# Eight-core attention + mixture-of-experts kernel: the roots of two layernorms taken by GpSimd's power function

## The chip, the cores and the metric

The kernel runs on the eight cores of one Trainium2 chip, one sequence of the batch on each core; nothing is exchanged between them. The metric is the device time of the slowest core, in microseconds (us). The program is about 140 us long, so one tenth of a microsecond is 0.07%.

## What is computed

`x` has shape (8, 256, 256): a batch of eight sequences of 256 tokens with 256 channels. Cut to what matters here:

```python
def _layernorm(x, eps=1e-05):
    m, v = mean(x), var(x)                      # over the 256 channels
    return (x - m) / sqrt(v + eps)

x = _layernorm(x + attn_a(x))                   # layer A: 16 heads of 16, 4 kv heads, window of 128 + sink of 4
def ffn(x):                                     # layer B
    h = x + attn_b(layernorm(x) * w1 + b1)      # 16 heads of 128, rotary positions, causal
    return h + moe(layernorm(h) * w2 + b2)      # 4 experts of 256 -> 256 -> 256, top 2 weighted
x = _layernorm(x + ffn(x))                      # the last rows
```

Every layernorm needs `(variance + 1e-5) ** -0.5` for each token. The change is about how that number is had in two places: for `h` of the second tile of tokens, and for the last rows.

## The kernel before

The 256 tokens of a core are two tiles of 128, tile 0 and tile 1; a token is a partition. Everything stays in the core's own memory between the layers. The instruction stream of each engine is written out by hand, and semaphores order the engines. TensorE (`pe`) does the matmuls, ScalarE (`act`) exponentials, gelu and copies, VectorE (`dve`) maxima, rotary products and layernorm arithmetic, GpSimd (`pool`) splits, rotary sums and normalisations, SyncE (`sp`) the transfers.

The stages, in order of time:

1. Layer A's attention. Meanwhile 32 chunks of layer B's weights (`stage0` to `stage7`, 128 x 512 each) arrive. ScalarE writes each chunk's rounded high part to `w_hi`, and GpSimd then subtracts it to give `w_lo` (`split_low(c)`, line 414, chunk `c` of 24). A matmul of layer B is three passes over high and low parts (lines 125 to 127).
2. Layer B's attention in a software pipeline over steps `s`. At step `s`, VectorE runs `row_inverse(s - 1)` (line 756), `max_job(s)` (line 750), `split_ot_low(s - 4)` (line 760) and `rope(s + 4)` (line 739, four products), and TensorE scores, transposes, weighs and projects the queries and keys of head `s + 5`. The projection of head `h` needs `rope(h - 2)` to have emptied its bank: `qk_bank` for even heads, `v_bank` for odd ones.
3. The end. For tile 1, `add_attention(1)` (line 767) gives `h`; ten `layernorm_h` steps on VectorE (lines 155 to 165) give `xn`; TensorE's `transpose_h(1)` (line 1090) waits for them, and the router (`gate`, line 1223) and the experts (lines 1237, 1268 and 1280) follow. `mix_last` (line 864) adds the last experts' weighted output to tile 1, `layernorm_last` (lines 874 to 884) normalises it, and SyncE stores it.

`layernorm_stage` takes its root from an integer guess and four polynomial steps (lines 143 and 134 to 139), all on 128 x 1 operands. `layernorm_last` takes ScalarE's Sqrt (line 654), a reciprocal and one correcting step. GpSimd does stages 4 to 9 of the last layernorm of tile 0 (`O_POOL_FROM`) and the sums `add_x` (line 445).

Of the kernel before, what the change touches and what calls it, by code (L numbers as in the profile page):

```python
# [19 lines left out]
ALU = mybir.AluOpType  # L20
# [3 lines left out]
P = 128  # L24
# [89 lines left out]

LN_COUNT, LNX_COUNT = 10, 8

LNO_COUNT = 8

O_POOL_FROM = 4
N_ROUTE, R_SHIFTED, R_GAP = 15, 1, 12  # L120
# [50 lines left out]
def build(nc, x, xt_in, w_a_in, w_out_a, consts_in_, w_b, w_moe, cols_in_, rows_in_, be2_in_, out):  # L171
    with ExitStack() as ctx:
        def sb(name, shape, dt=F32):
            return ctx.enter_context(nc.sbuf_tensor(name, shape, dt))
# [4 lines left out]
        def sem(name):  # L179
            return ctx.enter_context(nc.semaphore(name))  # L180
# [7 lines left out]
        def in_arena(where, name, pattern=None, **sizes):  # L188
# [49 lines left out]
              for i, n in enumerate("aho") for t in range(TT)}  # L238
# [68 lines left out]
        hb_done, xh_done, bias_done, comb_psum, comb_done, bias_psum, bias_added, stored, dve_passed = (  # L307
            sem(n) for n in ("hb_done", "xh_done", "bias_done", "comb_psum", "comb_done", "bias_psum", "bias_added",
                             "stored", "dve_passed"))
        comb_zeroed, eps_done, half_down, half_mixed, last_ln, last_sqrt = (  # L310
            sem(n) for n in ("comb_zeroed", "eps_done", "half_down", "half_mixed", "last_ln", "last_sqrt"))

        be2_rows, comb_rows = stage[3][:, 0:C], stage[4][:, 0:P]
        last_stats, last_root = sb("last_stats", [P, 2, 6]), sb("last_root", [P, 5])

        x_view = x.rearrange("(t p) c -> p t c", p=P)
        out_view = out.rearrange("(t p) c -> p t c", p=P)  # L320
# [48 lines left out]
        with nc.Block() as block:  # L369
# [40 lines left out]
            @block.gpsimd  # L410
            def _(pool):
                def split_low(c):
                    pool.wait_ge(w_hi_act, c + 1)
                    pool.tensor_tensor(w_lo[:, region(c)], stage[c % NSTAGE][:, :], w_hi[:, region(c)].bitcast(F32),  # L414
                                       ALU.subtract).then_inc(w_lo_done, 1)

                def split_out_low(h):

                    pool.wait_ge(w_hi_act, O_AT + h + 1)
                    w = out_region(h)  # L420
                    pool.tensor_tensor(w_lo[:, w], head_out_weights(h), w_hi[:, w].bitcast(F32), ALU.subtract)\  # L421
                        .then_inc(w_lo_done, 1)

                def normalise(j):

                    i, n = j % NPROBS_B, P * (JOBS[j][0] + 1)
                    pool.wait_ge(inv_b, j + 1)
                    pool.tensor_tensor(probs_b[:, i, 0:n], probs_b[:, i, 0:n],  # L428
                                       row_inv_b[:, i:i + 1].broadcast_to([P, n]), ALU.mult).then_inc(probs_pool, 1)

                def rotate(p):

                    pool.wait_ge(rope_done, ROPES * (p + 1))
                    if p >= NROT:
                        pool.wait_ge(scores_b, 2 * (p - NROT + 1))
                    for x, op in enumerate((ALU.subtract, ALU.add)):
                        a, b = (qk_ring[:, p % NROT, 2 * x + i] for i in range(2))
                        pool.tensor_tensor(q0_rot[p % NROT][:, x, :], a[:, 0:P], b[:, 0:P], op)
                        ins = pool.tensor_tensor(rot[:, p, x, :], a[:, P:2 * T], b[:, P:2 * T], op)  # L439
                    ins.then_inc(rot_done, 1)  # L440

                def add_x(tile):

                    pool.wait_ge(h_done, tile + 1)
                    pool.tensor_tensor(zp[:, tile, :], xs[:, tile, :], h_sb[:, tile, :], ALU.add).then_inc(xh_done, 1)

                pool.memset(max_a, 0.0).then_inc(zeroed_a, 1)
                pool.memset(v_a, 0.0).then_inc(zeroed_a, 1)
                for c in range(O_AT):
                    split_low(c)  # L450
                for s in range(-LEAD_ADD, NJ + LAG_NORM):
                    if s - LAG_NORM >= H:
                        normalise(s - LAG_NORM)
                    if s % 2 == 0 and s + LEAD_ADD < H:
                        rotate((s + LEAD_ADD) // 2)
                    if 0 <= s - O_SPLIT_AT < H:
                        split_out_low(s - O_SPLIT_AT)
                    if s == H_AT + 1:
                        add_x(0)
                pool.memset(comb_rows, 0.0).then_inc(comb_zeroed, 1)  # L460
                pool.memset(last_root[:, 4:5], 4.0 * EPS).then_inc(eps_done, 1)
                add_x(1)
                for n in range(O_POOL_FROM, LN_COUNT):
                    layernorm_stage(pool, n, 0, mix[:, 0, :], mix[:, 0, :], ln["o", 0], ln_done["o"], dve_passed)

            @block.scalar
            def _(act):
# [178 lines left out]
                for e in (2, 3):  # L646
# [1 line left out]
                act.wait_ge(comb_zeroed, 1)  # L648
                act.wait_ge(comb_psum, 1)
                act.activation(comb_rows[0:E, :], y_bank[0][0:E, 0:P], ACT.Copy).then_inc(comb_done, 1)  # L650
                act.activation(warm[:, 1:2], warm[:, 0:1], ACT.Sqrt)
                act.wait_ge(eps_done, 1)
                act.wait_ge(last_ln, 3)
                act.activation(last_root[:, 0:1], ln["o", 1][1][:, 1:2], ACT.Sqrt, bias=last_root[:, 4:5], scale=4.0)\
                   .then_inc(last_sqrt, 1)

            @block.vector
            def _(dve):
# [209 lines left out]

                def layernorm_last():


                    mv, (u, neg, w, y) = ln["o", 1][1], (last_root[:, i:i + 1] for i in range(4))
                    dve.wait_ge(last_ln, 2)
                    dve.bn_aggr(mv, last_stats[:, :, :]).then_inc(last_ln, 1)
                    dve.wait_ge(last_ln, 3)
                    dve.tensor_scalar(neg, mv[:, 1:2], -4.0, -4.0 * EPS, ALU.mult, ALU.add).then_inc(last_ln, 1)
                    dve.wait_ge(last_sqrt, 1)
                    dve.reciprocal(u, u).then_inc(last_ln, 1)
                    dve.wait_ge(last_ln, 5)
                    dve.tensor_scalar(w, u, u, neg, ALU.mult, ALU.mult).then_inc(last_ln, 1)  # L880
                    dve.wait_ge(last_ln, 6)
                    dve.tensor_scalar(y, w, 3.0, u, ALU.add, ALU.mult).then_inc(last_ln, 1)
                    dve.wait_ge(last_ln, 7)
                    dve.tensor_scalar(mix[:, 1, :], mix[:, 1, :], mv[:, 0:1], y, ALU.subtract, ALU.mult).then_inc(last_ln, 1)

                def add_biases():

# [47 lines left out]
                for s in range(-LEAD_ROPE, NJ + LAG_SPLIT):  # L935
                    def tail(k):

                        n = STAGES_PER_STEP * (s - LN_H_AT) + k
                        if 0 <= n < LN_COUNT:
                            layernorm_h(0, n)  # L940
                        n = STAGES_PER_STEP * (s - X1_AT) + k
                        if 0 <= n < TT * LNX_COUNT:
                            layernorm_x1(n // LNX_COUNT, n % LNX_COUNT)
                        n = STAGES_PER_STEP * (s - ROUTE_AT) + k - ROUTE_OFFSET
                        if 0 <= n < N_ROUTE - 1:
                            route_step(0, n)
                        if s == TILT_AT + 1 and k == STAGES_PER_STEP - 1:
                            route_step(0, N_ROUTE - 1)

                    tail(0)  # L950
                    if 0 <= s - LAG_NORM < NJ:
                        row_inverse(s - LAG_NORM)
                    tail(1)
                    if s == 0:
                        rope(LEAD_ROPE)
                    if 0 <= s < NJ:
                        max_job(s)
                    tail(2)
                    if 0 <= s - LAG_SPLIT < NJ:
                        split_ot_low(s - LAG_SPLIT)  # L960
                    if s != 0 and s + LEAD_ROPE < H:
                        rope(s + LEAD_ROPE)
                    if s == HB_AT:
                        add_bo()
                    if s == H_AT:
                        add_attention(0)
                    if s == H2T_AT:
                        affine(0, "ln2", h2t_bank[0], h2t_psum, h2t_dve)
                    tail(3)
                    if 0 <= s - BIAS_AT < E:  # L970
                        expert_bias(s - BIAS_AT)
                add_attention(1)
                for n in range(LN_COUNT):
                    layernorm_h(1, n)

                mix_expert(0, 0)
                affine(1, "ln2", h2t_bank[1], h2t_psum, h2t_dve)
# [18 lines left out]
            def _(pe):  # L996
# [208 lines left out]
                        .then_inc(o_proj, 1)  # L1205

                def transpose_h(tile):
                    pe.wait_ge(ln_done["h"], LN_COUNT * (tile + 1))

                    if tile:  # L1210
                        pe.wait_ge(pt_done_b, NJ)
                        pe.wait_ge(units_done, 2 * KC)
                    else:
                        pe.wait_ge(rope_done, ROPES * HPAIRS)
                        pe.wait_ge(v_done, TT * VBLOCKS)
                    transpose_tile(xn[:, tile, :], [b[:, 0:P] for b in h2t_bank[tile]], h2t_psum)
# [253 lines left out]
```

## Time and profile before

| what | value |
|---|---|
| time before, median of three runs (lowest to highest) | 141.16 us (140.22 to 150.13) |
| time of the profiled execution | 139.38 us |
| its span, first to last instruction of the slowest core | 137.6 us |
| spans of the eight cores | 136.5 to 137.6 us |
| granted TensorE clock, mean of each core | 0.990 to 0.999 |
| TensorE busy with matmuls | 128.5 us, 93% of the span |
| VectorE / ScalarE / GpSimd busy | 67% / 62% / 58% |

The profiled execution's own time is 1.8 us over its span; the rest of a run lies before the first and after the last instruction. The eight cores run the same program and end within 1.1 us of each other. The shares of busy time are averages over stages with different limits, so the reading below goes by stretches of the timeline.

### The profile page before, as it was taken

Reading aid. Unit: us, or ns where it says so; the run is one execution under the profiler, and the core shown is the slowest. Engines: PE = TensorE matmul, PEld = TensorE weight load, DVE = VectorE, ACT = ScalarE, POOL = GpSimd, SP = SyncE. Lnnn points to the kernel's source line nnn. Section 1 sums busy time; section 2 is a strip of 40 time slices with the busy share of each in tenths; the row PEclk is TensorE's granted clock in tenths of the full one; section 3 lists DMA queues with packets and bytes.
Section 4 is the critical chain, followed back from the end, with each engine's and each line's share of the span. In section 5 each row is a group of like instructions: output and inputs, shape, how many; then the busy total and the mean of one; then the engine's idle time right before and its main releaser. Section 6 shows DMA issues by size and latency. Waiting matters only on the chain.

```text
span 137.6 us, 2979 instructions; the slowest of 8 cores (136.5 to 137.6 us)
## 1 busy us (share of the span) xinstructions
PE 128.5 (93%) x939; PEld 103.7 (75%) x939; DVE 91.5 (67%) x347; ACT 85.6 (62%) x255; POOL 79.4 (58%) x104
## 2 busy tenths in 40 slices
PE   5999999997999999999999998999999999999950
PEld 2589654433879989898999886678889888979840
DVE  1066692149665778987977944788974377687783
ACT  4165808888786215665845769767774478886820
POOL 4029993139999997999797794233543134010250
PEclk9999999999999999999999999999999999999999
DMA  3999989823777730000000003993000000000011
GB/s 79 221 264 310 229 232 284 275 79 77 198 198 206 217 104 5 0 0 2 0 5 0 2 0 98 252 341 155 0 5 0 2 0 5 2 0 0 0 42 39
DMA packets 6911, 13.51 MB, mean 98 GB/s; under 512 B 880, under 2 KB 2032, under 8 KB 6640
## 3 DMA queue, kind: packets, MB, share of 16 engines
q1 hardware_dynamic: 6608, 13.06, 33.8%
q10 hardware_dynamic: 288, 0.26, 0.8%
q8 instruction: 8, 0.13, 0.4%
q14 instruction: 7, 0.06, 0.2%
HBM read 13.05 MB, written 0.26 MB: 97 GB/s over the span
## 4 chain that ended last, share of the span: by engine, by line
PE 80%; DVE 9%; issue 4%; ACT 3%; POOL 2%; DVEq 0%; ACTq 0%; POOLq 0%
PE s_bank L1162 9%; PE t_bank L1173 5%; PE qk_bank L125 3%; PE y_bank L126 3%; PE y_bank L125 3%; PE y_bank L127 3%; PE o_bank L1192 3%; PE v_bank L125 3%; PE y_bank L1192 3%; PE s_bank L1286 3%; PE v_bank L1237 3%; PE v_bank L126 3%; PE v_bank L127 3%; PE qk_bank L126 3%; PE qk_bank L127 3%
## 5 line engine op out<-in xcount | busy, mean ns | idle before, releaser
L414 POOL TENSOR_TENSOR w_lo<-stage,w_hi 128x512 fp32r<-128x512 f32 x24 | 30.0, 1284 | 15.1 <-ACT w_hi L473 15.1
L544 ACT ACTIVATE pt_b<-t_bank 128x128 f32<-128x128 f32 (+1 forms) x32 | 10.6, 330 | 19.3 <-PE t_bank L1173 19.2
L428 POOL TENSOR_TENSOR arena<-arena,rows_b 128x256 f32<-128x256 f32 x16 | 10.0, 623 | 18.9 <-DVE rows_b L756 18.9
L521 ACT ACTIVATE arena<-arena,rows_b 128x128 f32<-128x128 f32 (+1 forms) x32 | 14.4, 449 | 4.0 <-DVE rows_b L750 3.9
L750 DVE CUSTOM_DVE_ANT_0 arena<-s_bank,consts 128x128 f32<-128x128 f32 (+1 forms) x32 | 11.3, 353 | 7.7 <-issue 4.6
L439 POOL TENSOR_TENSOR rot<-qk_ring 128x384 f32<-128x384 f32 x16 | 16.2, 1011 | 0.0
L739 DVE SCALAR_TENSOR_TENSOR qk_ring<-qk_bank,cols,consts 128x256 f32<-128x256 f32 x32 | 13.2, 476 | 3.5 <-PE qk_bank L127 3.5
L421 POOL TENSOR_TENSOR w_lo<-stage,w_hi 128x256 fp32r<-128x256 f32 x16 | 11.7, 735 | 5.4 <-ACT w_hi L480 5.3
L473 ACT ACTIVATE w_hi<-stage 128x512 fp32r<-128x512 f32 x24 | 14.0, 632 | 0.5 <-DMA stage<-w_b_dram 0.4
L739 DVE SCALAR_TENSOR_TENSOR qk_ring<-v_bank,cols,consts 128x256 f32<-128x256 f32 x32 | 13.2, 475 | 0.0
L1173 PE MATMUL t_bank<-consts,arena 128*128 128x128 f32 x48 | 11.5, 294 | 0.6 <-ACT arena L528 0.5
L125 PE MATMUL y_bank<-w_hi,ot_halves 128*128 128x256 f32 x32 | 11.1, 348 | 0.0
L125 PE MATMUL v_bank<-ht_hi,w_lo 128*128 128x256 f32 x32 | 9.4, 295 | 0.2 <-POOL w_lo L421 0.2
L125 PE MATMUL qk_bank<-ht_hi,w_lo 128*128 128x256 f32 x32 | 9.3, 291 | 0.2 <-DVE qk_ring L739 0.2
L1173 PEld LDWEIGHTS t_bank<-consts,arena 128*128 128x128 f32 x48 | 5.7, 140 | 5.0 <-issue 2.8
L1162 PE MATMUL s_bank<-rot 64*128 64x256 f32 x64 | 9.1, 401 | 0.3 <-DVE rows_b L750 0.2
L126 PE MATMUL y_bank<-w_lo,ot_halves 128*128 128x256 f32 x32 | 9.0, 281 | 0.0
L127 PE MATMUL y_bank<-w_hi,ot_halves 128*128 128x256 f32 x32 | 9.0, 280 | 0.0
L127 PE MATMUL v_bank<-ht_hi,w_hi 128*128 128x256 f32 x32 | 8.9, 280 | 0.0
L126 PE MATMUL v_bank<-ht_lo,w_hi 128*128 128x256 f32 x32 | 8.9, 279 | 0.0
L126 PE MATMUL qk_bank<-ht_lo,w_hi 128*128 128x256 f32 x32 | 8.9, 277 | 0.0
L127 PE MATMUL qk_bank<-ht_hi,w_hi 128*128 128x256 f32 x32 | 8.9, 277 | 0.0
(298 smaller groups left out, 385.1 us busy)
## 6 DMA issues: line engine op xcount, KB each, us to landing
stage<-w_b_dram SPq DMA_DIRECT2D x32, 256.0 KB, 4.1
arena<-w_moe_dram SPq DMA_DIRECT2D x2, 1024.0 KB, 10.7
qk_ring<-rows_dram SPq DMA_DIRECT2D x1, 640.0 KB, 6.0
consts<-consts_dram SPq DMA_DIRECT2D x1, 392.0 KB, 7.2
arena<-w_a_dram SPq DMA_DIRECT2D x2, 144.0 KB, 4.8
arena<-xt_dram SPq DMA_DIRECT2D x1, 256.0 KB, 4.3
xs<-x_dram SPq DMA_DIRECT2D x1, 256.0 KB, 6.7
arena<-w_out_a_dram SPq DMA_DIRECT2D x1, 256.0 KB, 6.9
```

Of the source, the lines that this page charges most:

```text
L125: pe.matmul(out, lhs_lo, rhs_hi, start=start, stop=False, skip_group_check=True)
L126: pe.matmul(out, lhs_hi, rhs_lo, start=False, stop=False, skip_group_check=True)
L127: return pe.matmul(out, lhs_hi, rhs_hi, start=False, stop=stop, skip_group_check=True)
L414: pool.tensor_tensor(w_lo[:, region(c)], stage[c % NSTAGE][:, :], w_hi[:, region(c)].bitcast(F32), ALU.subtract).then_inc(w_lo_done, 1)
L421: pool.tensor_tensor(w_lo[:, w], head_out_weights(h), w_hi[:, w].bitcast(F32), ALU.subtract)\
L439: ins = pool.tensor_tensor(rot[:, p, x, :], a[:, P:2 * T], b[:, P:2 * T], op)
L473: act.activation(w_hi[:, region(c)], stage[c % NSTAGE][:, :], ACT.Copy).then_inc(w_hi_act, 1)
L521: act.activation(probs_b[:, i, 0:n], probs_b[:, i, 0:n], ACT.Exp, bias=neg_max_b[:, i:i + 1], scale=-1.0, accum_out=row_sum_b[:, i:i + 1]) ...
L739: dve.scalar_tensor_tensor(out=qk_ring[:, p % NROT, at, part], in0=qkp_bank[x][:, part], scalar=col(name, c), in1=factor, op0=ALU.add, op1 ...
L750: dve.tensor_tensor_reduce(probs_b[:, i, 0:n], s_bank[j % 2][:, 0:n], mask_b[tile], -SCALE_B, -MASKED, ALU.add, ALU.min, neg_max_b[:, i:i ...
L1162: ins = pe.matmul(s_bank[(j + i) % 2][:, 0:n], rot[r, p, x, 0:P] if tile else q0_rot[p % NROT][r, x, :], rot[r, p, x, P:P + n], start=(x = ...
L1173: ins = pe.transpose(t_bank[:, kt * P:kt * P + P], probs_b[:, j % NPROBS_B, kt * P:kt * P + P], ident)
```

## The change

Both roots are taken by one GpSimd instruction, a `tensor_tensor` with the operation `pow`, on 128 x 1 operands: base variance + eps, exponent from `last_root[:, 3:4]`. The exponent is -0.5, unless a trial finds the power inexact: early on, GpSimd raises `x*x + eps` of 128 x 8 elements of `x` to -0.5, and at step 4 of the pipeline VectorE computes from the result, in seven small instructions, how far `r*r*base` is from 1, and from that the exponent. Gone are the integer guess and its polynomial steps for tile 1 of `h` (six VectorE instructions), and for the last rows ScalarE's load of the Sqrt table, its root, and VectorE's reciprocal, negated variance and correcting step. The layernorm of `h` of tile 1 is now four VectorE instructions and a power; that of the last rows keeps its statistics, adds eps on VectorE, waits for GpSimd, and normalises.

```diff
+LNO_COUNT, LNH1_COUNT = 5, 4
+TRIAL, TRIAL_AFTER, TRIAL_CHECK_AT, TRIAL_STEPS = 8, 9, 4, 7
...
@@ gpsimd @@
                 for c in range(O_AT):
                     split_low(c)
+                    if c == TRIAL_AFTER:
+                        base = trial[:, 0, :]
+                        pool.memset(trial[:, 2, :], -0.5).then_inc(trial_x, 1)
+                        pool.wait_ge(x_in, 16)
+                        pool.tensor_tensor(base, xs[:, 1, 0:TRIAL], xs[:, 1, 0:TRIAL], ALU.mult).then_inc(trial_x, 1)
+                        pool.wait_ge(trial_x, 2)
+                        pool.tensor_scalar(base, base, EPS, None, ALU.add).then_inc(trial_x, 1)
+                        pool.wait_ge(trial_x, 3)
+                        pool.tensor_tensor(trial[:, 1, :], base, trial[:, 2, :], ALU.pow).then_inc(trial_power, 1)
...
                 pool.memset(comb_rows, 0.0).then_inc(comb_zeroed, 1)
-                pool.memset(last_root[:, 4:5], 4.0 * EPS).then_inc(eps_done, 1)
                 add_x(1)
+                pool.wait_ge(trial_done, TRIAL_STEPS)
+                pool.wait_ge(ln_done["h"], LN_COUNT + 3)
+                pool.tensor_tensor(ln["h", 1][2][:, 0:1], ln["h", 1][2][:, 1:2], last_root[:, 3:4], ALU.pow)\
+                    .then_inc(power_done, 1)
                 for n in range(O_POOL_FROM, LN_COUNT):
                     layernorm_stage(pool, n, 0, mix[:, 0, :], mix[:, 0, :], ln["o", 0], ln_done["o"], dve_passed)
+                pool.wait_ge(last_ln, 4)
+                pool.tensor_tensor(last_root[:, 1:2], last_root[:, 0:1], last_root[:, 3:4], ALU.pow).then_inc(power_done, 1)
...
@@ scalar, the end @@
-                act.activation(warm[:, 1:2], warm[:, 0:1], ACT.Sqrt)
-                act.wait_ge(eps_done, 1)
-                act.wait_ge(last_ln, 3)
-                act.activation(last_root[:, 0:1], ln["o", 1][1][:, 1:2], ACT.Sqrt, bias=last_root[:, 4:5], scale=4.0)\
-                   .then_inc(last_sqrt, 1)
...
@@ vector @@
                 def layernorm_last():
...
-                    dve.tensor_scalar(neg, mv[:, 1:2], -4.0, -4.0 * EPS, ALU.mult, ALU.add).then_inc(last_ln, 1)
-                    dve.wait_ge(last_sqrt, 1)
-                    dve.reciprocal(u, u).then_inc(last_ln, 1)
-                    dve.wait_ge(last_ln, 5)
-                    dve.tensor_scalar(w, u, u, neg, ALU.mult, ALU.mult).then_inc(last_ln, 1)
-                    dve.wait_ge(last_ln, 6)
-                    dve.tensor_scalar(y, w, 3.0, u, ALU.add, ALU.mult).then_inc(last_ln, 1)
-                    dve.wait_ge(last_ln, 7)
-                    dve.tensor_scalar(mix[:, 1, :], mix[:, 1, :], mv[:, 0:1], y, ALU.subtract, ALU.mult).then_inc(last_ln, 1)
+                    dve.tensor_scalar(var, mv[:, 1:2], EPS, None, ALU.add).then_inc(last_ln, 1)
+                    dve.wait_ge(power_done, 2)
+                    dve.tensor_scalar(mix[:, 1, :], mix[:, 1, :], mv[:, 0:1], root, ALU.subtract, ALU.mult).then_inc(last_ln, 1)
+
+                def layernorm_h1():
+                    stats, mv, work = ln["h", 1]
+                    dve.bn_stats(stats, h_sb[:, 1, :]).then_inc(ln_done["h"], 1)
+                    dve.wait_ge(ln_done["h"], LN_COUNT + 1)
+                    dve.bn_aggr(mv, stats).then_inc(ln_done["h"], 1)
+                    dve.wait_ge(ln_done["h"], LN_COUNT + 2)
+                    dve.tensor_scalar(work[:, 1:2], mv[:, 1:2], EPS, None, ALU.add).then_inc(ln_done["h"], 1)
+                    dve.wait_ge(power_done, 1)
+                    dve.tensor_scalar(xn[:, 1, :], h_sb[:, 1, :], mv[:, 0:1], work[:, 0:1], ALU.subtract, ALU.mult)\
+                       .then_inc(ln_done["h"], 1)
+
+                def check_power():
+                    base, r, w, square = (trial[:, i, :] for i in range(4))
...
+                    dve.wait_ge(trial_power, 1)
+                    dve.tensor_tensor(w, r, r, ALU.mult).then_inc(trial_done, 1)
...
...
@@ vector, the pipeline @@
                     if 0 <= s - BIAS_AT < E:
                         expert_bias(s - BIAS_AT)
+                    if s == TRIAL_CHECK_AT:
+                        check_power()
                 add_attention(1)
-                for n in range(LN_COUNT):
-                    layernorm_h(1, n)
+                layernorm_h1()
```

Three places show where the instructions stand. The first is VectorE at step 4 of the pipeline, before the change; a product of `rope` reads its bank (`qk_bank`, `v_bank`) and writes `qk_ring`.

```order
L750 ISA arena,rows_b<-s_bank0,consts 128x128 [waits pt_psum_b,scores_b]
L750 ISA rows_b 128x1
L760 SCALAR_TENSOR_TENSOR ot_halves<-o_bank,cols,ot_halves 128x128 [waits ot_hi_done]
L739 SCALAR_TENSOR_TENSOR qk_ring<-qk_bank,cols,consts 128x256 [waits rot_done,qk_proj]
L739 SCALAR_TENSOR_TENSOR qk_ring<-qk_bank,cols,consts 128x256 x3
L756 RECIPROCAL rows_b<-rows_b 128x1 [waits exp_b]
L750 ISA arena,rows_b<-s_bank1,consts 128x128 [waits pt_psum_b,scores_b]
```

The same place with the change:

```order
L753 SCALAR_TENSOR_TENSOR qk_ring<-qk_bank,cols,consts 128x256 [waits rot_done,qk_proj]
L753 SCALAR_TENSOR_TENSOR qk_ring<-qk_bank,cols,consts 128x256 x3
L911 TENSOR_TENSOR trial<-trial 128x8 [waits trial_power]
L913 TENSOR_TENSOR trial<-trial 128x8 [waits trial_done]
L915 TENSOR_SCALAR trial<-trial 128x8 [waits trial_done]
L917 TENSOR_TENSOR trial<-trial 128x8 [waits trial_done]
L919 TENSOR_REDUCE last_root<-trial 128x1 [waits trial_done]
L921 TENSOR_SCALAR last_root<-last_root 128x1 [waits trial_done]
L923 TENSOR_SCALAR last_root<-last_root 128x1 [waits trial_done]
L770 RECIPROCAL rows_b<-rows_b 128x1 [waits exp_b]
L764 ISA arena,rows_b<-s_bank1,consts 128x128 [waits pt_psum_b,scores_b]
```

Seven instructions that wait on one another stand between the `rope` products of step 4 and the first row of step 5.

The second place is VectorE at the end of the program: the last statistics, and the root of the last rows, before the change.

```order
L874 BN_AGGR ln_work<-last_stats 128x2 [waits last_ln]
L876 TENSOR_SCALAR last_root<-ln_work 128x1 [waits last_ln]
L878 RECIPROCAL last_root<-last_root 128x1 [waits last_sqrt]
L880 TENSOR_SCALAR last_root<-last_root 128x1 [waits last_ln]
L882 TENSOR_SCALAR last_root<-last_root 128x1 [waits last_ln]
L884 TENSOR_SCALAR stage0<-stage0,ln_work,last_root 128x256 [waits last_ln]
```

And with the change:

```order
L887 BN_AGGR ln_work<-last_stats 128x2 [waits last_ln]
L889 TENSOR_SCALAR last_root<-ln_work 128x1 [waits last_ln]
L891 TENSOR_SCALAR stage0<-stage0,ln_work,last_root 128x256 [waits power_done]
```

Three rows and a wait for ScalarE went; a wait for GpSimd came.

The third place is GpSimd's end with the change, from `add_x(1)` on (`stage1` and `stage2` are `zp` and `h_sb`); before, the first, and the third to the eighth, stood there alone, under lines 445 and 134 to 165.

```order
L450 TENSOR_TENSOR stage1<-xs,stage2 128x256 [waits h_done]
L478 TENSOR_TENSOR ln_work<-ln_work,last_root 128x1 [waits ln_h_done,trial_done]
L136 TENSOR_SCALAR ln_work<-ln_work 128x1 [waits ln_o_done]
L138 TENSOR_SCALAR ln_work<-ln_work 128x1 [waits ln_o_done]
L140 TENSOR_SCALAR ln_work<-ln_work 128x1 [waits ln_o_done]
L136 TENSOR_SCALAR ln_work<-ln_work 128x1 [waits ln_o_done]
L141 TENSOR_SCALAR ln_work<-ln_work 128x1 [waits ln_o_done]
L167 TENSOR_SCALAR stage0<-stage0,ln_work 128x256 [waits ln_o_done]
L483 TENSOR_TENSOR last_root<-last_root 128x1 [waits last_ln]
```

The first power stands behind `add_x(1)`, the second behind all of tile 0's last layernorm.

## Rows read from the trace of the kernel before

**Rows 1.** The page: span, and shares of the chain of waits by engine.

```profile
span 137.6 us, 2979 instructions; the slowest of 8 cores (136.5 to 137.6 us)
...
PE 80%; DVE 9%; issue 4%; ACT 3%; POOL 2%; DVEq 0%; ACTq 0%; POOLq 0%
```

**Rows 2.** Timeline, VectorE, steps 4 to 6 (start, duration, instruction, idle before).

```profile
62.04 0.15 DVE L756 RECIPROCAL rows_b<-rows_b 128x1 f32<-128x1 f32 x1
62.11 0.27 DVE L750 CUSTOM_DVE_ANT_0 arena<-s_bank,consts 128x128 f32<-128x128 f32 x1
...
62.57 1.65 DVE L739 SCALAR_TENSOR_TENSOR qk_ring<-v_bank,cols,consts 128x256 f32<-128x256 f32 x4
64.14 0.15 DVE L756 RECIPROCAL rows_b<-rows_b 128x1 f32<-128x1 f32 x1
65.06 0.29 DVE L750 CUSTOM_DVE_ANT_0 arena<-s_bank,consts 128x128 f32<-128x128 f32 x1 [0.77 <-issue]
```

**Rows 3.** Timeline, TensorE's weight loads, the projections of heads 11 and 12.

```profile
65.09 0.19 PEld L125 LDWEIGHTS v_bank<-ht_hi,w_lo 128*128 128x128 f32 x1
...
66.98 0.30 PEld L1192 LDWEIGHTS o_bank<-pt_b,v_b 128*128 128x128 f32 x2
67.30 0.19 PEld L125 LDWEIGHTS qk_bank<-ht_hi,w_lo 128*128 128x128 f32 x1
```

**Rows 4.** Timeline, VectorE, four small routing steps, first and last.

```profile
126.82 0.17 DVE L808 TENSOR_SCALAR arena<-arena 128x4 f32<-128x4 f32 x1
...
127.42 0.16 DVE L817 TENSOR_REDUCE route_work<-arena 128x1 f32<-128x4 f32 x1
```

**Rows 5.** Timeline, GpSimd, chunks 9, 10 and 11 with the next.

```profile
23.09 1.27 POOL L414 TENSOR_TENSOR w_lo<-stage,w_hi 128x512 fp32r<-128x512 f32 x1 [2.30 <-ACT w_hi L473]
27.34 1.26 POOL L414 TENSOR_TENSOR w_lo<-stage,w_hi 128x512 fp32r<-128x512 f32 x1 [2.98 <-ACT w_hi L473]
30.75 2.50 POOL L414 TENSOR_TENSOR w_lo<-stage,w_hi 128x512 fp32r<-128x512 f32 x2 [2.15 <-ACT w_hi L473]
```

**Rows 6.** The tile `xs`: its transfer's issue and time to landing.

```profile
14.97 0.43 SPq L387 DMA_DIRECT2D xs<-x_dram  x1
...
DMA to landing us min/median/max: 6.7/6.7/6.7
```

**Rows 7.** Timeline, all engines, the layernorm of `h` of tile 1.

```profile
120.17 0.73 POOL L445 TENSOR_TENSOR stage<-xs,stage 128x256 f32<-128x256 f32 x1 [4.07 <-DVE stage L767]
...
120.35 2.76 PE L1268 MATMUL y_bank<-arena 128*128 128x256 f32 x12
...
120.91 0.15 DVE L161 TENSOR_SCALAR ln_work<-ln_work 128x1 f32<-128x1 f32 x1
...
122.65 0.41 DVE L165 TENSOR_SCALAR xn<-stage,ln_work 128x256 f32<-128x256 f32 x1
...
123.12 0.14 PEld L1090 LDWEIGHTS t_bank<-consts,xn 128*128 128x128 f32 x1 [0.42 <-DVE xn L165]
```

**Rows 8.** The chain of waits, TensorE's experts ahead of the transposes.

```profile
120.51 2.59 PE y_bank L1268 x12
```

**Rows 9.** Timeline, the root of the last rows.

```profile
129.80 1.28 ACT L651 ACT_TABLE_LOAD   x1
...
133.88 0.15 DVE L876 TENSOR_SCALAR last_root<-ln_work 128x1 f32<-128x1 f32 x1
133.94 0.29 ACT L654 ACTIVATE last_root<-ln_work,last_root 128x1 f32<-128x1 f32 x1 [2.65 <-DVE ln_work L874]
...
135.02 0.41 DVE L884 TENSOR_SCALAR stage<-stage,ln_work,last_root 128x256 f32<-128x256 f32 x1
```

**Rows 10.** GpSimd's instructions by line and shape (busy us, mean ns of one).

```profile
L165 POOL TENSOR_SCALAR stage<-stage,ln_work 128x256 f32<-128x256 f32 x1 | 1.2, 1219 | 0.1
...
L134 POOL TENSOR_SCALAR ln_work<-ln_work 128x1 f32<-128x1 f32 x2 | 0.7, 340 | 8.8 <-DVE ln_work L143 8.7
...
L461 POOL MEMSET last_root<- 128x1 f32 x1 | 0.1, 98 | 0.0
```

More of the change, by code:

```diff
@@ L115 @@
 LN_COUNT, LNX_COUNT = 10, 8
-LNO_COUNT = 8
+LNO_COUNT, LNH1_COUNT = 5, 4
+TRIAL, TRIAL_AFTER, TRIAL_CHECK_AT, TRIAL_STEPS = 8, 9, 4, 7
 O_POOL_FROM = 4
@@ L309, in build @@
                              "stored", "dve_passed"))
-        comb_zeroed, eps_done, half_down, half_mixed, last_ln, last_sqrt = (
-            sem(n) for n in ("comb_zeroed", "eps_done", "half_down", "half_mixed", "last_ln", "last_sqrt"))
+        comb_zeroed, half_down, half_mixed, last_ln, power_done, trial_x, trial_power, trial_done = (
+            sem(n) for n in (
+                "comb_zeroed", "half_down", "half_mixed", "last_ln", "power_done", "trial_x", "trial_power",
+                "trial_done"))
         be2_rows, comb_rows = stage[3][:, 0:C], stage[4][:, 0:P]
-        last_stats, last_root = sb("last_stats", [P, 2, 6]), sb("last_root", [P, 5])
+        last_stats, last_root = sb("last_stats", [P, 2, 6]), sb("last_root", [P, 4])
+        trial = sb("trial", [P, 4, TRIAL])
         x_view = x.rearrange("(t p) c -> p t c", p=P)
@@ L869, in layernorm_last @@
                 def layernorm_last():
-                    mv, (u, neg, w, y) = ln["o", 1][1], (last_root[:, i:i + 1] for i in range(4))
+                    mv, var, root = ln["o", 1][1], last_root[:, 0:1], last_root[:, 1:2]
                     dve.wait_ge(last_ln, 2)
@@ new lines, in check_power @@
+                def check_power():
+                    base, r, w, square = (trial[:, i, :] for i in range(4))
+                    worst, over, exponent = last_root[:, 0:1], last_root[:, 2:3], last_root[:, 3:4]
+                    dve.wait_ge(trial_power, 1)
+                    dve.tensor_tensor(w, r, r, ALU.mult).then_inc(trial_done, 1)
+                    dve.wait_ge(trial_done, 1)
+                    dve.tensor_tensor(w, w, base, ALU.mult).then_inc(trial_done, 1)
+                    dve.wait_ge(trial_done, 2)
+                    dve.tensor_scalar(w, w, -1.0, None, ALU.add).then_inc(trial_done, 1)
+                    dve.wait_ge(trial_done, 3)
+                    dve.tensor_tensor(square, w, w, ALU.mult).then_inc(trial_done, 1)
+                    dve.wait_ge(trial_done, 4)
+                    dve.tensor_reduce(worst, square, AX.X, ALU.max).then_inc(trial_done, 1)
+                    dve.wait_ge(trial_done, 5)
+                    dve.tensor_scalar(over, worst, 4e-12, 0.0, ALU.subtract, ALU.max).then_inc(trial_done, 1)
+                    dve.wait_ge(trial_done, 6)
+                    dve.tensor_scalar(exponent, over, -1e12, -0.5, ALU.mult, ALU.add).then_inc(trial_done, 1)
@@ L1207, in transpose_h @@
                 def transpose_h(tile):
-                    pe.wait_ge(ln_done["h"], LN_COUNT * (tile + 1))
+                    pe.wait_ge(ln_done["h"], LN_COUNT + tile * LNH1_COUNT)
                     if tile:
```

## The prediction

> **What bounds the kernel now.** I read the shares of the chain of waits first: TensorE holds 80% of the span, VectorE 9%, GpSimd 2% [rows 1]. So an edit to VectorE, ScalarE or GpSimd counts only where TensorE waits for it, or behind the last matmul. The change touches four such places, which I then read in the timeline one by one: the trial on GpSimd (about 24 us), the trial's check on VectorE (about 62 us), the layernorm of h of tile 1 (121 us) and the root of the last rows (134 us). For each the question is what the next engine waits for.
>
> **The power's own duration, p.** No row of this kernel shows a power. The operands are one element a partition, so what counts is a fixed cost and the arithmetic of one element. From below: GpSimd's 128x1 memset takes 0.10 us, and its 128x1 layernorm step of two operations 0.34 [rows 10]. From above, the dearest of its arithmetic instructions with these operations is the 128x256 normalisation, 1.22 us for 256 times as many elements [rows 10]. A power is more arithmetic than two multiplications, but on one element only; I take p = 0.45 us, nearest to the 0.34 row, and keep 0.10 and 1.22 as ends.
>
> **The trial on GpSimd.** Four instructions behind chunk 9: memset 0.10, a square and an addition at up to 0.34 each, a power p, and about 0.1 between dependent ones: 0.10 + 0.34 + 0.34 + 0.45 + 0.3 = 1.5 us. Chunk 9 ends at 23.09 + 1.27 = 24.36 and chunk 10 starts at 27.34; GpSimd was idle for 2.98 us, waiting for ScalarE [rows 5]. The trial also waits for `x`: issued at 14.97, landed 6.7 later, at 21.7 [rows 6], 2.7 us before it is asked for. Queued behind the trial is the split of chunk 10, which has the rest of that gap. Cost nil. What covers it is the 2.98 us, and behind chunk 10 another 2.15 us.
>
> **The check on VectorE.** Seven dependent instructions of at most 128x8. Four routing steps of that kind start at 126.82 to 127.42, so 0.20 us apart [rows 4]. The check then moves what stands behind it by 6 x 0.20 + 0.08 = 1.28 us: six intervals, and the usual 0.07 to 0.08 from one small start to the next independent one (62.04 to 62.11 [rows 2]). Queued behind are step 5's reciprocal, maximum, and `rope(9)`. VectorE has slack only before the maximum of step 6: it starts at 65.06, where it could have followed the reciprocal of 64.14 at 64.21, so 0.85 us [rows 2]. TensorE feels two things. First, the projection of head 11 needs `v_bank` empty: `rope(9)` ended at 62.57 + 1.65 = 64.22 and will end at 65.50; releases to TensorE take about 0.1, so the weights load at 65.62 and not at 65.09, 0.53 later [rows 2, 3]. Second, `rope(10)` follows the maximum of step 6, later by 1.28 - 0.85 = 0.43. TensorE runs through from 65.09 to 67.30 without a gap (66.98 + 0.30 is 67.28 [rows 3]), so the larger holds: **+0.53 us**. GpSimd's rotation waits for `rope(9)` too; the scores that read it come behind the projection of head 12, which is late itself, so I give it no price of its own. From here TensorE is the chain, with no reserve in which 0.5 us would be made up; I expect it to reach the end. Ends: nil, if some other slack that I don't see takes it, and 1.28, if the loop between the engines passes on all.
>
> **The layernorm of h of tile 1.** The variance plus eps is there at 120.91 + 0.15 = 121.06, as now. GpSimd's `add_x(1)` ends at 120.90 [rows 7], so the power can start at about 121.15, ends at 121.60, and the normalisation runs 121.66 to 122.07 where it ran to 123.06: 1.0 us earlier. But TensorE works on the three experts of tile 0 meanwhile: twelve matmuls from 120.35 at 2.59 / 12 = 0.216 us each, so it could start the transposes at 122.94, and it starts them at 123.12 [rows 7, 8]. Its weight loads stood idle for 0.42 us just then, released by the normalisation [rows 7]. The gain is **-0.17 us**, and the rest of the 1.0 is hidden. It holds up to p = 1.2; beyond p = 1.4 the transposes come later than now, by p - 1.4. Late next is TensorE itself. VectorE also reaches its first `mix_expert` sooner, which waits for TensorE anyway.
>
> **The root of the last rows.** Here all is on the path. Now, from the start of VectorE's negated variance (133.88) to the start of the normalisation (135.02) it is 1.14 us: ScalarE's root, a reciprocal, two steps [rows 9]. Then: eps added 133.88 to 134.03, 0.1 to GpSimd (an estimate from the 0.06 to 0.1 of VectorE's releases to TensorE above), p, 0.06 back (as from 123.06 to 123.12 [rows 7]): the normalisation starts at 134.20 + p, 0.82 - p earlier. With p = 0.45 **-0.37 us**. GpSimd should stand ready: its six steps for tile 0, among them two of 0.34 and one of 1.22 [rows 10], are released before VectorE mixes the last tile. What follows (store, landing) keeps its length.
>
> What leaves ScalarE costs nothing either way: the Sqrt table's load, 129.80 to 131.08, and its dummy root are done 2.65 us before the root is asked for [rows 9]. The Trainium skill (ScalarE: Activation LUTs, What ACT_TABLE_LOAD costs) puts a load at about 1.28 us and a whole switch of tables at 2.66. By that rule, taken as time saved, the sum would be 1.3 to 2.7 us lower; the row has the same 1.28 us, but under idle time, and so I leave it at nil.
>
> **The sum.** +0.53 - 0.17 - 0.37 = -0.01 us. The profiled execution (span 137.6, time 139.38) would take 139.4 again. The median of the three runs, 141.16, is 1.8 over it; the lowest was 140.22. I keep the difference and forecast **141.1 us**: no change that a measurement of this kernel, which tells about 2%, can see.
>
> **Rivals.**
> - *The check is hidden.* If the projections of heads 11 and 12 are held by something else, +0.53 falls away: -0.54, so 140.6. For it: VectorE shows idle time in every pair of steps [rows 2]. Against: 0.85 is less than 1.28. Chance 0.2.
> - *The power is slow: the other side.* If it isn't a fixed cost but long arithmetic, both places pay: 0.53 + (p - 0.82) + (p - 1.41) = 2p - 1.7 us. It breaks even at p = 0.85 or so (where tile 1 still gains its 0.17) and is over 2% from p = 2.25; at 2.5 it is +3.3, so 144.5. For it: GpSimd's 128x1 steps are slower than VectorE's already (0.34 [rows 10] against 0.2 or less [rows 4]), and the power appears in no row. Against: no 128x1 instruction here is over 0.34. Chance 0.1 for p over 2.25, 0.12 for 0.9 to 2.25 (141.5 to 143.9).
> - *The first power is dear.* If its first use costs microseconds, the trial takes them. It is free to 2.98 + 2.15 = 5.1 us from chunk 9 [rows 5]; beyond that the splits, which run back to back from 30.75, and the rotations behind them are late, and the first scores with them. At 7 us that is up to +1.9: 143.0 at most. Chance 0.05. The Trainium skill (GPSIMD Engine Reference, 2.1 Instruction dispatch) says that the first call to a freshly loaded GpSimd kernel pays about 6 us with no row of its own; by that estimate the trial would be at 7.5 us, and the sum up to 2.4 us higher.
> - *The exponent or power isn't used as said*: the instructions stand in the order and none depends on data for its time. Nil.
>
> **How the numbers follow.** The forecast has 0.52; with the hidden check, 0.72 lies within 0.6 us of before. The range goes from 139.8 (hidden check, fastest power, a median as low as the lowest run shown) to 142.8 (p of about 1.7). Faster by over 2%: 0.02, since all of the tail's root is 1.14 us and 2% is 2.8; slower by over 2%: 0.09; within: 0.89.
>
> **What the profile after would show.** One power row at about 24 to 26 us and no later start of chunk 10; seven trial rows about 0.2 apart between `rope(8)` and the reciprocal of step 5; TensorE's head 11 projection 0.5 later; transposes of tile 1 right behind the twelve matmuls, idle before them gone; last normalisation 0.6 to 0.8 us behind the addition of eps, where 1.14 stood. I am wrong if a power row is over 1 us, if TensorE makes up the 0.5 before the end, or if the check's interval isn't 0.20.

## The result, and the profile after

The changed kernel is slower: 141.17 us median of 20 runs (140.65 to 141.56), against 140.49 us median of 20 runs of the kernel before. The ratio is 1.0049, 95% interval 1.0033 to 1.0066, so +0.69 us, between 0.46 and 0.93. It is far below 2%, but clear of noise; the forecast was 141.1 us, no change. Ratios, here and below, leave out the executions of 150 us and more, a slower state of the chip in which cores of a die show a granted clock of 0.82 to 0.86.

In the profiled execution of the changed kernel cores 0 and 1 show a lower TensorE clock than the others (0.972). Theirs was 0.81 from about 49 us to 64 us, a stretch that begins some 14 us before the check. So the rows below are those of core 2, whose clock is 1.000. In the profiled executions of the experiments that keep the check's long rows, all eight cores show 0.990 or more, so the lower clock isn't owed to the check.

The page of core 2, as in [rows 1]; the last figures are the spans of all cores, and the slowest took 139.1 us:

```profile
span 138.2 us, 2978 instructions; the slowest of 8 cores (138.1 to 139.1 us)
```

GpSimd's timeline at the trial, the place of [rows 5]; its memset starts at 23.70. The power of 128x8 elements takes 1.68 us; chunk 10 starts at 26.74, still 0.66 us after the trial's end:

```profile
24.39 1.68 POOL L464 TENSOR_TENSOR trial<-trial 128x8 f32<-128x8 f32 x1
26.74 1.26 POOL L419 TENSOR_TENSOR w_lo<-stage,w_hi 128x512 fp32r<-128x512 f32 x1 [0.66 <-ACT w_hi L492]
```

VectorE's timeline at step 4, the place of [rows 2]: from the maximum of step 4 to that of step 6.

```profile
59.48 0.29 DVE L764 CUSTOM_DVE_ANT_0 arena<-s_bank,consts 128x128 f32<-128x128 f32 x1 [0.71 <-issue]
...
59.96 1.65 DVE L753 SCALAR_TENSOR_TENSOR qk_ring<-qk_bank,cols,consts 128x256 f32<-128x256 f32 x4
61.53 0.60 DVE L911 TENSOR_TENSOR trial<-trial 128x8 f32<-128x8 f32 x1
62.16 0.66 DVE L913 TENSOR_TENSOR trial<-trial 128x8 f32<-128x8 f32 x1
62.85 0.17 DVE L915 TENSOR_SCALAR trial<-trial 128x8 f32<-128x8 f32 x1
63.06 0.17 DVE L917 TENSOR_TENSOR trial<-trial 128x8 f32<-128x8 f32 x1
...
63.71 0.15 DVE L770 RECIPROCAL rows_b<-rows_b 128x1 f32<-128x1 f32 x1
...
65.95 0.27 DVE L764 CUSTOM_DVE_ANT_0 arena<-s_bank,consts 128x128 f32<-128x128 f32 x1
```

GpSimd's timeline of the same time and core:

```profile
61.07 1.03 POOL L444 TENSOR_TENSOR rot<-qk_ring 128x384 f32<-128x384 f32 x1
62.03 0.77 POOL L426 TENSOR_TENSOR w_lo<-stage,w_hi 128x256 fp32r<-128x256 f32 x1
65.07 0.73 POOL L426 TENSOR_TENSOR w_lo<-stage,w_hi 128x256 fp32r<-128x256 f32 x1 [2.28 <-PE s_bank L1202]
```

Read the two together. The same kind of instruction on the same tile takes 0.17 us at 63.06 and 0.60 and 0.66 us at 61.53 and 62.16. The first ends at 62.13, and GpSimd's rotation (`rot`) at 62.10; the second ends at 62.82, and GpSimd's split at 62.80. From 62.80 on GpSimd is idle, and nothing on VectorE is long any more. The check moves the reciprocal of step 5, which could have started at 61.53, by 63.71 - 61.53 = 2.18 us, not by 1.28.

The kernel before had GpSimd just as busy at this place (core 5, where the first row behind `rope` of step 4 starts at 62.04 [rows 2]):

```profile
61.63 1.00 POOL L439 TENSOR_TENSOR rot<-qk_ring 128x384 f32<-128x384 f32 x1
62.59 1.55 POOL L421 TENSOR_TENSOR w_lo<-stage,w_hi 128x256 fp32r<-128x256 f32 x2
```

What TensorE makes of it, its rows that idled before they started:

```profile
64.28 0.71 PE L1202 MATMUL s_bank<-rot,q_rot 64*128 64x128 f32 x8 [0.54 <-DVE rows_b L764]
66.11 0.36 PE L127 MATMUL v_bank<-ht_hi,w_lo 128*128 128x256 f32 x1 [0.63 <-DVE qk_ring L753]
```

It waits twice in this pair of steps: for the maximum of step 5, which frees the bank of the next scores, and for `rope(9)`. In the kernel before neither place has idle time:

```profile
64.17 0.72 PE L1162 MATMUL s_bank<-rot,q_rot 64*128 64x128 f32 x8
...
65.12 0.36 PE L125 MATMUL v_bank<-ht_hi,w_lo 128*128 128x256 f32 x1
```

The two maxima (59.48 and 65.95) are 6.47 us apart where they were 5.07 (59.99 and 65.06 on core 5).

The layernorm of `h` of tile 1, the place of [rows 7]:

```profile
121.33 2.76 PE L1308 MATMUL y_bank<-arena 128*128 128x256 f32 x12
...
121.78 0.15 DVE L900 TENSOR_SCALAR ln_work<-ln_work 128x1 f32<-128x1 f32 x1
122.08 0.56 POOL L478 TENSOR_TENSOR ln_work<-ln_work,last_root 128x1 f32<-128x1 f32 x1 [0.20 <-DVE ln_work L900]
122.67 0.41 DVE L902 TENSOR_SCALAR xn<-stage,ln_work 128x256 f32<-128x256 f32 x1 [0.74 <-POOL ln_work L478]
...
123.93 0.27 PE L1130 MATMUL t_bank<-consts,xn 128*128 128x128 f32 x1
...
124.14 1.03 PE L1308 MATMUL y_bank<-arena 128*128 128x256 f32 x4
```

`xn` is ready at 123.08, and the transposes start at 123.93, right behind the twelve matmuls: 2.60 us after their start, where it was 2.77 [rows 7]. The next experts' matmuls behind them start 2.81 us after the twelve, where it was 3.05: 0.24 us sooner.

The root of the last rows, the place of [rows 9]:

```profile
134.63 0.15 DVE L889 TENSOR_SCALAR last_root<-ln_work 128x1 f32<-128x1 f32 x1
134.87 0.57 POOL L483 TENSOR_TENSOR last_root<-last_root 128x1 f32<-128x1 f32 x1 [1.29 <-DVE last_root L889]
135.48 0.42 DVE L891 TENSOR_SCALAR stage<-stage,ln_work,last_root 128x256 f32<-128x256 f32 x1 [0.69 <-POOL last_root L483]
```

From the eps step to the normalisation 0.85 us, where 1.14 stood [rows 9].

Because a single execution's cores start their stages up to 1 us apart, I compare stretches within a core, between starts of VectorE's rows. The table has them in us, for the kernels of all experiments below; each is the usual value of the eight cores (each core lies within 0.15 of it, but for two cores of the changed kernel, below). M4 and M6 are the maxima of steps 4 and 6, H the addition of attention of tile 1, B that of the biases, S the last statistics (`BN_AGGR`), N the last normalisation.

| kernel | M4 to M6 | M4 to H | H to B | S to N | ratio to before (95%) |
|---|---|---|---|---|---|
| before | 5.07 | 59.70 | 11.25 | 1.39 | 1 |
| changed | 6.47 | 61.16 | 11.02 | 1.09 | 1.0049 (1.0033 to 1.0066) |
| no trial, no check | 5.07 | 59.66 | 11.01 | 1.09 | 0.9972 (0.9959 to 0.9984) |
| products of one operand | 6.49 | 61.17 | 11.01 | 1.09 | 1.0083 (1.0061 to 1.0106) |
| check early | 5.07 | 59.77 | 11.02 | 1.09 | 0.9969 (0.9955 to 0.9983) |
| check at step 12 | 5.08 | 60.11 | 11.02 | 1.09 | 0.9995 (0.9982 to 1.0009) |
| one element, one operand | 5.48 | 60.18 | 11.01 | 1.09 | 0.9998 (0.9983 to 1.0014) |
| one element, two operands | 6.46 | 61.15 | 11.02 | 1.09 | 1.0073 (1.0050 to 1.0096) |
| power for h alone | 5.07 | 59.70 | 11.01 | 1.39 | 0.9983 (0.9970 to 0.9995) |

On cores 0 and 1 of the changed kernel, those with the lower clock, TensorE and GpSimd stood elsewhere when the check came, only its first row was long (0.58 and 0.56), and M4 to M6 is 5.95, M4 to H 60.6. The stretches sum to +1.46 - 0.23 - 0.30 = +0.93 us on six cores and about +0.4 on those two; the measured difference, 0.46 to 0.93, lies between them. The two experiments below that keep both long rows on all eight cores measure 1.0 and 1.2 us over the kernel before (ratios 1.0073 and 1.0083).

### The profile page after: what moved, and what is told of

Same layout as the page of the kernel before. It is cut to its first block, busy times and chain, and to the rows that moved or that the text cites. A ratio compares the mean times of both kernels' runs of the same rounds, so it can differ in the third digit from the quotient of the medians.

```text
span 139.1 us, 2978 instructions; the slowest of 8 cores (138.1 to 139.1 us)
## 1 busy us (share of the span) xinstructions
PE 130.0 (93%) x939; PEld 105.7 (76%) x939; DVE 91.4 (66%) x345; ACT 84.1 (60%) x252; POOL 82.6 (59%) x109
## 4 chain that ended last, share of the span: by engine, by line
PE 80%; DVE 9%; issue 4%; POOL 2%; ACT 2%; POOLq 0%; ACTq 0%; DVEq 0%
PE s_bank L1202 10%; PE t_bank L1213 5%; PE qk_bank L127 4%; PE v_bank L127 3%; PE o_bank L1232 3%; PE qk_bank L128 3%; PE qk_bank L129 3%; PE v_bank L128 3%; PE v_bank L129 3%; PE y_bank L129 3%; PE y_bank L127 3%; PE y_bank L128 3%; PE y_bank L1232 3%; PE s_bank L1326 3%; PE y_bank L1308 2%
```

## Experiments

All are edits of the changed kernel, except where said, and are compared with runs of the kernel before on the same chip.

**Without trial and check.**

```diff
-                    if c == TRIAL_AFTER: ... (the trial on GpSimd)
-                    if s == TRIAL_CHECK_AT: check_power()
-                pool.wait_ge(trial_done, TRIAL_STEPS)
+                pool.wait_ge(trial_done, 1)
+                dve.memset(last_root[:, 3:4], -0.5).then_inc(trial_done, 1)
```

> Leaves out the trial and its check: VectorE writes the exponent -0.5 once at the start, both powers stay. Theory A (the changed kernel's loss is the check on VectorE alone): the stretch from the maximum of step 4 to the addition of attention of tile 1 is again 59.7 us as before the change, where it was 61.2 on six cores and 60.6 on two; the layernorm of h and the last root keep their 0.53 us of gain; the time is 0.4 to 0.6 us below the kernel before, ratio 0.996. Rival B (the powers themselves, or the longer life of some other wait, cost it): the ratio stays above 1.

Measured: 138.93 us against 139.39, ratio 0.9972 (0.9959 to 0.9984), about -0.4 us. M4 to H is back at 59.66. So the two powers do bring time, and the loss is all in the trial and its check. The rival falls. Which of the two it is, the run with the check early tells.

**Products of one operand.** The check's instructions stay in their places with their waits, but compute nothing of use. Is it the second operand that makes the check's rows long?

```diff
-                    dve.tensor_tensor(w, r, r, ALU.mult)
+                    dve.tensor_scalar(w, r, 1.0, None, ALU.mult)
-                    dve.tensor_tensor(w, w, base, ALU.mult)
+                    dve.tensor_scalar(w, base, 0.0, None, ALU.mult)
-                    dve.tensor_scalar(w, w, -1.0, None, ALU.add)
+                    dve.tensor_scalar(w, w, 1.0, None, ALU.mult)
-                    dve.tensor_tensor(square, w, w, ALU.mult)
+                    dve.tensor_scalar(square, w, 1.0, None, ALU.mult)
```

> The check keeps its seven instructions in their places and with their waits, but its three products of two operands are products of one operand with a constant, so it doesn't check anything. Theory A (a VectorE instruction that reads two operands from on-chip memory stands still while GpSimd's instruction runs): the first two rows of the check take 0.17 us where they took 0.56 to 0.66, the check moves what is behind it by 1.28 us, TensorE loses 0.5 us, and the time is 0.4 to 0.8 us below the changed kernel's, ratio to the kernel before about 1.000. Rival B (the first rows are long because they wait for the trial's data or for their semaphores): they stay at 0.5 to 0.7 us and the time is the changed kernel's, 1.005.

Measured: ratio 1.0083, M4 to M6 6.49: nothing was gained. VectorE's timeline on core 2:

```profile
61.52 0.61 DVE L911 TENSOR_SCALAR trial<-trial 128x8 f32<-128x8 f32 x1
62.17 0.66 DVE L913 TENSOR_SCALAR trial<-trial 128x8 f32<-128x8 f32 x1
```

and GpSimd's:

```profile
61.11 1.00 POOL L444 TENSOR_TENSOR rot<-qk_ring 128x384 f32<-128x384 f32 x1
62.06 0.73 POOL L426 TENSOR_TENSOR w_lo<-stage,w_hi 128x256 fp32r<-128x256 f32 x1
```

Theory A as I had put it, with the second operand as the one condition, falls. Again the long rows end with GpSimd's, at 62.13 (62.11) and 62.83 (62.79). But a 128x1 row of the same operation isn't held in this kernel: in the timeline of before, the root's steps run at their usual 0.15 to 0.27 us beside GpSimd's normalisations. That led to theory C, below: the length counts as well. The other theory, of a wait for the trial's data or for semaphores, isn't told apart by this run; the runs of one element do that.

**The check early**, where VectorE waits for TensorE's projection in layer A.

```diff
                 normalise_a(0)
+                check_power()
                 for n in range(LN_COUNT):
                     layernorms_a(0, n)
...
-                    if s == TRIAL_CHECK_AT:
-                        check_power()
```

> The check, whole, stands on VectorE ahead of the first layernorm of layer A, in the 2.7 us in which VectorE waits for TensorE's projection. Theory A: it takes 1.3 to 2 us of that wait and delays nothing; the time is that of the kernel without the trial, ratio 0.996. Rival B (the check costs wherever it is, because the wait for the power of 1.7 us is added): the first layernorm starts 0.5 us or more later and the ratio is 1.000 or above.

Measured: 139.03 us against 139.39, ratio 0.9969. VectorE's timeline on core 0:

```profile
26.50 0.17 DVE L911 TENSOR_TENSOR trial<-trial 128x8 f32<-128x8 f32 x1 [0.20 <-POOL trial L464]
26.70 0.17 DVE L913 TENSOR_TENSOR trial<-trial 128x8 f32<-128x8 f32 x1
...
27.69 0.15 DVE L923 TENSOR_SCALAR last_root<-last_root 128x1 f32<-128x1 f32 x1
28.96 0.43 DVE L703 TENSOR_TENSOR qk_bank<-qk_bank,xs 128x256 f32<-128x256 f32 x1 [1.12 <-PE qk_bank L1144]
```

GpSimd stands idle between the trial and chunk 10 here, and the very products that were long at step 4 take 0.17. The whole check is 1.34 us, and VectorE still waits 1.12 us for TensorE. Here the check costs nothing that can be measured. The trial on GpSimd is still in this kernel, so the loss of the changed kernel is the check's, at its place.

**The check at step 12**, after the last rotary products.

```diff
-TRIAL, TRIAL_AFTER, TRIAL_CHECK_AT, TRIAL_STEPS = 8, 9, 4, 7
+TRIAL, TRIAL_AFTER, TRIAL_CHECK_AT, TRIAL_STEPS = 8, 9, 12, 7
```

> The check, whole, stands at step 12 of the pipeline, after the last rotary products, where TensorE works on the values of tile 1 and VectorE is idle half the time. Theory A (the loss is one of slack in the loop of the rotary products): its first rows may still be held up by GpSimd's rotations, 0.5 us each, but TensorE isn't delayed, ratio 0.996 to 0.998. Rival B (TensorE feels every delay of VectorE in the pipeline): the loss stays at 1 us or more, ratio 1.004.

Measured: ratio 0.9995, outside of what either had said. VectorE's timeline on core 5:

```profile
79.81 0.16 DVE L911 TENSOR_TENSOR trial<-trial 128x8 f32<-128x8 f32 x1
80.00 0.89 DVE L913 TENSOR_TENSOR trial<-trial 128x8 f32<-128x8 f32 x1
80.93 0.39 DVE L915 TENSOR_SCALAR trial<-trial 128x8 f32<-128x8 f32 x1
81.35 0.94 DVE L917 TENSOR_TENSOR trial<-trial 128x8 f32<-128x8 f32 x1
82.32 0.16 DVE L919 TENSOR_REDUCE last_root<-trial 128x1 f32<-128x8 f32 x1
```

and GpSimd's:

```profile
79.86 1.00 POOL L444 TENSOR_TENSOR rot<-qk_ring 128x384 f32<-128x384 f32 x1
80.82 0.46 POOL L443 TENSOR_TENSOR q_rot<-qk_ring 128x128 f32<-128x128 f32 x1
81.24 1.02 POOL L444 TENSOR_TENSOR rot<-qk_ring 128x384 f32<-128x384 f32 x1
82.21 0.74 POOL L426 TENSOR_TENSOR w_lo<-stage,w_hi 128x256 fp32r<-128x256 f32 x1
```

The rows at 80.00, 80.93 and 81.35 wait, each until one instruction of GpSimd is done: 80.89 (80.86), 81.32 (81.28), 82.29 (82.26). The one at 80.93 has one operand of eight elements. The check's first row ran across the end of one of GpSimd's instructions (79.90) and the start of the next (79.86), and the reduction runs beside the split. The check takes 3.0 us here; VectorE's idle time takes most of it, and TensorE loses 0.4 (M4 to H 60.11).

**One element, one operand**, to tell length from operands.

```diff
 (products of one operand, as above)
-TRIAL, TRIAL_AFTER, TRIAL_CHECK_AT, TRIAL_STEPS = 8, 9, 4, 7
+TRIAL, TRIAL_AFTER, TRIAL_CHECK_AT, TRIAL_STEPS = 1, 9, 4, 7
```

> The check at step 4 as in the run with products of one operand (it checks nothing), and the trial is of one element a partition and not eight. The run with one operand showed the first two rows still long. Theory C (VectorE stands still while GpSimd's instruction runs when its instruction reads two operands from on-chip memory, or one whose length of eight lets it read more than one element at a time; an instruction of 128x1 with one operand runs beside GpSimd): all seven rows take 0.15 us, the check moves what is behind it by 1.25 us, the stretch from the maximum of step 4 to that of step 6 is 5.5 us (5.07 without a check, 6.49 with the held one), ratio 1.000. Rival D (any instruction on the trial's tile is held): the first two rows stay at 0.6 us and the stretch at 6.4.

Measured: ratio 0.9998, M4 to M6 5.48. VectorE's timeline on core 0:

```profile
61.74 0.14 DVE L911 TENSOR_SCALAR trial<-trial 128x1 f32<-128x1 f32 x1
61.92 0.15 DVE L913 TENSOR_SCALAR trial<-trial 128x1 f32<-128x1 f32 x1
...
62.94 0.15 DVE L770 RECIPROCAL rows_b<-rows_b 128x1 f32<-128x1 f32 x1
```

GpSimd's rotation runs meanwhile, to 62.31, and nothing waits for it:

```profile
61.30 1.01 POOL L444 TENSOR_TENSOR rot<-qk_ring 128x384 f32<-128x384 f32 x1
```

The waits and their order are those of the changed kernel, so semaphores and the trial's data aren't what made the rows long. The check takes 62.94 - 61.74 = 1.20 us and costs TensorE 60.18 - 59.70 = 0.48, as theory C has it.

**One element, two operands.**

```diff
-TRIAL, TRIAL_AFTER, TRIAL_CHECK_AT, TRIAL_STEPS = 8, 9, 4, 7
+TRIAL, TRIAL_AFTER, TRIAL_CHECK_AT, TRIAL_STEPS = 1, 9, 4, 7
```

> The changed kernel whole, but with a trial of one element a partition and not eight. Theory C: the products of two operands are held by GpSimd's instructions whatever their length, so the first rows still take 0.6 us each and the stretch from the maximum of step 4 to that of step 6 is 6.4 us, ratio 1.005; the trial's power takes 0.55 us and not 1.68. Rival D (length is what counts, not the number of operands): all rows 0.16 us, the stretch 5.5 us, ratio 1.000.

Measured: ratio 1.0073, M4 to M6 6.46. VectorE's timeline on core 0:

```profile
61.80 0.64 DVE L911 TENSOR_TENSOR trial<-trial 128x1 f32<-128x1 f32 x1
62.48 0.65 DVE L913 TENSOR_TENSOR trial<-trial 128x1 f32<-128x1 f32 x1
```

and GpSimd's:

```profile
61.39 1.03 POOL L444 TENSOR_TENSOR rot<-qk_ring 128x384 f32<-128x384 f32 x1
62.35 0.76 POOL L426 TENSOR_TENSOR w_lo<-stage,w_hi 128x256 fp32r<-128x256 f32 x1
```

A single element a partition, and the products wait again, until 62.44 (62.42) and 63.13 (63.11); rival D falls. The third product, at 63.35 with GpSimd idle, takes 0.16. The trial's power, of one element, takes 0.58 us here against 1.68 with eight.

**The power for h alone**, no trial, ScalarE's root for the last rows as before. The edit is shown against the kernel without trial and check; in the run the exponent lies in `last_root[:, 5:6]`.

```diff
-                pool.wait_ge(last_ln, 4)
-                pool.tensor_tensor(last_root[:, 1:2], last_root[:, 0:1], last_root[:, 3:4], ALU.pow).then_inc(power_done, 1)
+                act.activation(last_root[:, 0:1], ln["o", 1][1][:, 1:2], ACT.Sqrt, bias=last_root[:, 4:5], scale=4.0)
+                (and layernorm_last as before)
```

> One part alone, without trial and check: the root of h of tile 1 by GpSimd's power, the root of the last rows as before by ScalarE. Theory A: the stretch from the addition of attention of tile 1 to that of the biases is 11.01 us (11.25 before), and the last rows' stretch from the statistics to the normalisation is 1.39 as before; ratio 0.998. Rival (the two gains are not independent, because both powers stand in one queue with GpSimd's other work): either stretch differs from these by over 0.1 us.

Measured: ratio 0.9983 (0.9970 to 0.9995). H to B is 11.01, S to N 1.39. The gain from `h` stands alone: 0.24 us; the 0.30 of the last rows goes with their own power.

## Why the prediction was wrong

**The power's duration: right. The trial: mis-sized, at no cost.** p was put at 0.45 and is 0.56; the bounds were 0.10 and 1.22. The trial's power of eight elements took 1.68 us, not p: I had not scaled it with its elements. A power row over 1 us was one of the prediction's own signs of being wrong. The whole trial took 23.70 to 26.07, 2.4 us and not 1.5, and the idle time of 2.98 us hid it all the same, with 0.66 left.

**The check: the step that failed.** The cost of the check on VectorE, and with it the term +0.53, was too small. "The check then moves what stands behind it by 6 x 0.20 + 0.08 = 1.28 us." It moved it by 2.18. The interval of 0.20 holds for the rows that run freely, and with only such rows the check cost 1.20 us and TensorE 0.48, against 0.53 foretold. What was missing is that two of its rows stand still while GpSimd's current instruction runs, +0.43 and +0.49 us. The way from the check to TensorE was right: put 2.18 in place of 1.28, and the slack of 0.85 gives 2.18 - 0.85 = 1.33, the wait for `v_bank` gives 0.53 + 0.90 = 1.43, and the maxima moved apart by 1.40. So the term +0.53 should have been about +1.4. I took the price of a row from the routing steps [rows 4], which run when GpSimd is idle, and did not ask what GpSimd does at 62 us, where the rows of the kernel before show it at work without a gap from 61.63 to 64.14. That trace even has a row of this kind. Four additions on VectorE with two operands in on-chip memory have the same shape (line 841): the first, at 115.58 beside GpSimd's normalisation, takes 0.62 us, and the others, with GpSimd idle, 0.47 to 0.48.

The Trainium skill (SBUF — State Buffer, SBUF: two separate sides) says of VectorE and GpSimd that they share a pair of memory ports which whoever comes first keeps for its whole instruction, and that a VectorE operation needs it when it has two inputs in SBUF (against a GpSimd operation that reads SBUF) or runs in a mode that uses two ports. The runs agree: products of two operands were held with eight elements and with one (0.60 and 0.64 us against 0.17 and 0.16), one-operand rows with eight (0.61) and not with one (0.14), a reduction was not, and the rows ended within 0.04 us of GpSimd's. That the one-operand rows of eight elements ran in such a mode is not shown by a run. Held against the check's first two rows beforehand, it would have pointed to the loss.

**The layernorm of h: right, a little small.** -0.17 was foretold, the transposes come 0.17 us sooner, and the matmuls behind them 0.24 (H to B is 0.23 shorter). The normalisation starts 0.89 us behind the start of the addition of eps where it was 1.74, so 0.85 sooner and not 1.0; TensorE hides the rest, as said.

**The last root: right in mechanism, a little large.** -0.37 foretold, -0.30 found, and the normalisation stands 0.85 us behind the addition of eps, not 0.6 to 0.8: p is 0.57, and the release from VectorE to GpSimd took 0.09 as assumed. The Sqrt table's load had no price, as its row had said.

**The sum.** -0.01 was foretold; with the check at its real price it is 1.4 - 0.24 - 0.30, about +0.9. That 141.17 us is next to the 141.1 of the forecast is chance: the median of the kernel before, over 20 runs, is 140.49 and not the 141.16 of the three runs shown, and the change is clear of noise where none was forecast. Had the check been right, the error of p alone would have made little. The prediction's break-even point for p is a slip, though: with the gain of 0.17 kept its sum is p - 0.46, which is nil at 0.46 and not at 0.85. The rival that ended on the slower side, a slow power, was not the cause; the dear first power wasn't either (0.58 us at its first use in the one-element trial); and the cause was not among the rivals. The hidden check was wrong by the same rows.

**A better version.** The kernel with the check early keeps the guard and both powers. At 0.9969 (0.9955 to 0.9983) of the kernel before and with the changed one at 1.0049, it beats both, though by less than 1%; the kernel without the trial (0.9972) is no faster.

## What to carry to other kernels

Price a small VectorE instruction at the place where it will stand, and look there at what GpSimd does. With two operands in on-chip memory, or with one of eight elements a partition (one of a single element was not held), it waited for GpSimd's current instruction, up to 0.94 us where it took 0.17 alone. A step that has nothing to do with the critical loop belongs where its engine waits for another one; the same seven instructions cost 1.4 us at step 4, 0.4 at step 12 and nothing measurable in layer A. When a root is taken off the path, look first at how much of it the next engine was waiting for: of 0.85 us saved on `h`, TensorE got 0.24.

## What the runs showed of the hardware

GpSimd's power takes 0.55 to 0.58 us for one element a partition and 1.68 for eight, so some 0.16 us more for each, an estimate from these two sizes; it ran no slower on its first use in the program than on the later ones (0.58 in the one-element trial, 0.56 and 0.57 at the end). VectorE's small rows beside GpSimd's: a product of two operands was held with eight elements and with one, a row of one operand with eight and not with one, a reduction not.

Left open: with seven more instructions on VectorE ahead of it, the stretch of steps 8 to 12 is 0.25 us longer and the one from step 12 to H about 0.2 shorter, in every kernel that has them there, the check early among them; without them it isn't. The two nearly cancel (0.07 us in M4 to H), and I did not test the cause.
